# Graph convolution with residual and layer norm: loads behind the first strip held back, and a rearranged last tile

**Profile.** The page is one execution under the profiler, slowest core; times in us unless marked ns, Lnnn a source line. Parts: engine busy times, 40 slices in busy tenths (PEclk is TensorE's granted clock), DMA queues, the critical chain, the costliest instruction groups (busy, mean ns, idle before and its releaser), DMA issues.

```text
span 175.8 us, 2136 instructions
## 1 busy us (share of the span) xinstructions
PE 167.8 (95%) x780; PEld 139.2 (79%) x780; DVE 104.5 (59%) x208; ACT 50.9 (29%) x70; POOL 22.7 (13%) x40
## 2 busy tenths in 40 slices
PE   6979999999999999999999999999999999999970
PEld 6968888888888887777788888888888888888970
DVE  6688997967998538184154637436364363541532
ACT  2144444324443356372171122112211122110000
POOL 1123423412441000000000101011010110100101
PEclk9999999999999999999999999999999999999996
DMA  5999999999943900012011022211312111101011
GB/s 176 405 415 413 410 404 413 401 181 319 406 122 74 297 0 2 0 35 60 0 37 34 0 75 82 85 60 60 119 50 75 60 35 60 60 4 60 2 57 35
DMA packets 8898, 24.53 MB, mean 140 GB/s; under 512 B 1162, under 2 KB 1418, under 8 KB 8888
## 3 DMA queue, kind: packets, MB, share of 16 engines
q1 hardware_dynamic: 8436, 23.68, 39.1%
q10 hardware_dynamic: 452, 0.71, 1.2%
HBM read 20.21 MB, written 2.77 MB: 131 GB/s over the span
## 4 chain that ended last, share of the span: by engine, by line
PE 87%; issue 4%; DMA 3%; DVE 2%; POOL 1%; ACTq 0%; POOLq 0%; ACT 0%; DVEq 0%
PE bank L582 18%; PE bank L580 18%; PE bank L581 18%; PE bank L619 9%; PE bank L624 9%; PE bank L629 9%; DMA AT<-in_adjt 3%; PE bank L587 3%; PE bank L586 3%; ACTq L352 0%; DVE stats L512 0%; DVE xs L509 0%; POOLq L82 0%; POOL power L307 0%; POOL rstd L312 0%
## 5 line engine op out<-in xcount | busy, mean ns | idle before, releaser
L581 PE MATMUL bank<-u_lo,w_hi 128*128 128x512 f32 (+1 forms) x96 | 35.6, 371 | 0.0
L582 PE MATMUL bank<-u_hi,w_lo 128*128 128x512 f32 (+1 forms) x96 | 35.6, 371 | 0.0
L580 PE MATMUL bank<-u_hi,w_hi 128*128 128x512 f32 (+1 forms) x96 | 35.6, 371 | 0.0
L386 ACT ACTIVATE w_hi<-AT 128x640 fp32r<-128x640 f32 (+1 forms) x22 | 15.7, 718 | 51.1 <-PE bank L587 28.3
L509 DVE TENSOR_TENSOR xs<-bank,xs 128x512 f32<-128x512 f32 (+1 forms) x12 | 7.8, 646 | 28.4 <-PE bank L587 28.4
L582 PE MATMUL bank<-v_hi,w_lo 128*128 128x512 f32 (+2 forms) x62 | 23.8, 383 | 0.0
L580 PE MATMUL bank<-v_hi,w_hi 128*128 128x512 f32 (+2 forms) x62 | 23.8, 383 | 0.0
L581 PE MATMUL bank<-v_lo,w_hi 128*128 128x512 f32 (+2 forms) x62 | 23.8, 383 | 0.0
L504 DVE TENSOR_TENSOR w_lo<-AT,w_hi 128x640 fp32r<-128x640 f32 (+1 forms) x22 | 17.4, 793 | 5.3 <-ACT w_hi L386 5.1
L312 POOL TENSOR_TENSOR rstd<-veps,mhalf 128x1 f32<-128x1 f32 (+1 forms) x11 | 6.0, 550 | 111.9 <-DVE veps L524 111.9
L580 PEld LDWEIGHTS bank<-u_hi,w_hi 128*128 128x128 f32 (+1 forms) x96 | 17.3, 181 | 3.2
(11 more groups left out here) (54 smaller groups left out, 179.6 us busy)
## 6 DMA issues: line engine op xcount, KB each, us to landing
AT<-in_adjt SPq DMA_DIRECT2D x9, 677.0 KB, 17.3
xs<-in_x SPq DMA_DIRECT2D x20, 256.0 KB, 5.5
ring_early<-in_adj SPq DMA_DIRECT2D x7, 677.0 KB, 17.1
out<-xs SPq DMA_DIRECT2D x10, 256.0 KB, 2.0
ring_own<-in_adj SPq DMA_DIRECT2D x2, 677.0 KB, 12.0
ring_own<-in_adj SPq DMA_DIRECT2D x2, 256.0 KB, 4.0
AT<-in_adjt ACTq DMA_DIRECT2D x2, 256.0 KB, 4.2
t_hi<-t_hi SPq DMA_DIRECT2D x2, 253.9 KB
```

Source lines behind the costliest of these rows:

```text
L386: nc.scalar.activation(at_part(w_hi, i, h, m), at_source(i, h, m), ACT.Copy).then_inc(h_hi_done, 1)
L580: nc.tensor.matmul(dst, hi, v_high, start=first, stop=False)
L581: nc.tensor.matmul(dst, hi, v_low, start=False, stop=False)
L582: return nc.tensor.matmul(dst, lo, v_high, start=False, stop=last)
```

**Starting point.**

- median of 3 runs: 177.53 us (177.32 to 177.56)
- the profiled execution, its own time: 177.6 us
- span in the profile: 175.8 us
- TensorE busy: 167.8 us (95%)
- VectorE, ScalarE, GpSimd busy: 104.5, 50.9, 22.7 us
- chain that ended last, by engine: TensorE 87%, issue 4%, DMA 3%, VectorE 2%, GpSimd 1%
- `adjt` pieces of 256 KB from ScalarE's queue: the first issued at 0.74 us; 4.2 us from issue to landing (median of two)
- `x` of a full strip, 256 KB: 5.5 us from issue to landing (median of 20)
- DMA traffic, 4 to 10 us: 406 GB/s
- products of the last tile, 74x256: one about every 0.12 us

**Task.**

```python
def adjacent_mat(adj):
    adj = adj + jnp.eye(adj.shape[0], dtype=adj.dtype)
    deg = jnp.sum(adj, axis=1)
    dinv = jnp.where(deg > 0, deg ** (-0.5), 0.0).astype(adj.dtype)
    return dinv[:, None] * adj * dinv[None, :]

m = adjacent_mat((adj + adj.T) * 0.5)
z = x + (adj @ m) @ x
mean = jnp.mean(z, axis=-1, keepdims=True)
var = jnp.var(z, axis=-1, keepdims=True)
out = (z - mean) / jnp.sqrt(var + 1e-5)
```

**Patch.** SyncE waits, after the three pieces of strip 0's `adj`, for the first piece of strip 0's `adjt` before it issues x of strip 0 and everything behind. The factor 0.5 leaves the degree and x (both at once, which leaves the product as it was), strip 0's three partial sums are added by one reduction, and the slots of two buffers are padded. In all tiles epsilon is added to the statistics before they are aggregated, and GpSimd reads the variance directly. In the last tile, ScalarE writes the right half of x into the PSUM bank after one product has opened the sum there, and the products are accumulated on top; the statistics of that half are taken from PSUM. The mean is subtracted while GpSimd computes the power, VectorE doing the left and ScalarE the right half, and each scales its own half. SyncE then issues both stores of the tile, 64 rows first and 10 rows behind them.

```diff
@@ block.sync
             for c, (c0, c1) in enumerate(chunks(0)):
                 sp.dma_start(ring_strip(0, P, c0, c1), adj[0:P, c0:c1]).then_inc(ca_here[c], 16)
+
+            sp.wait_ge(ct_here[0], 16)
             load_x(0)
...
-                p = min(p, SPLIT) if i == T else p
-                sp.dma_start(out[i * P:i * P + p, :], xs[:p, e, :]).then_inc(out_done[e], 16)
+                if i == T:
+                    sp.wait_ge(ln_right, 1)
+                    sp.dma_start(out[i * P:i * P + SPLIT, :], xs[:SPLIT, e, :]).then_inc(out_done[e], 16)
+                    sp.dma_start(out[i * P + SPLIT:N, :], xs[SPLIT:p, e, :]).then_inc(out_done[e], 16)
+                else:
+                    sp.dma_start(out[i * P:i * P + p, :], xs[:p, e, :]).then_inc(out_done[e], 16)
@@ block.gpsimd
-                pool.wait_ge(veps_done, i + 1)
-                nc.gpsimd.tensor_tensor(rstd[:p, e:e + 1], veps[:p, e:e + 1], mhalf[:p, :],
+                pool.wait_ge(mean_done, i + 1)
+                nc.gpsimd.tensor_tensor(rstd[:p, e:e + 1], mv[:p, e, 1:2], mhalf[:p, :],
                                         ALU.pow).then_inc(rstd_done, 1)
+        def last_half(g):
+            return bank[LAST_BANK[g]][:TAIL, g * DH:(g + 1) * DH]
@@ block.scalar
-            act.wait_ge(ln_done, NT)
-            act.dma_start(out[T * P + SPLIT:N, :], xs[SPLIT:TAIL, T % NX, :]).then_inc(out_end, 16)
+            right = xs[:TAIL, T % NX, DH:D]
+            act.wait_ge(res_here[T % NX], res_landed(T))
+            act.wait_ge(begun, 1)
+            nc.scalar.activation(last_half(1), right, ACT.Copy).then_inc(added, 1)
+            act.wait_ge(minus_done, 1)
+            nc.scalar.activation(right, last_half(1), ACT.Identity, bias=minus_mean[:TAIL, :]).then_inc(right_done, 1)
+            act.wait_ge(right_done, 1)
+            act.wait_ge(rstd_done, NT)
+            nc.scalar.activation(right, right, ACT.Copy, scale=rstd[:TAIL, T % 2:T % 2 + 1]).then_inc(ln_right, 1)
@@ block.vector
-                    if d == 0 and c == 1:
-                        dve.wait_ge(s_done, 2)
-                        nc.vector.tensor_scalar(sum01[:, :], sums[:, 0, 0:1], sums[:, 0, 1:2], None,
-                                                ALU.add).then_inc(sum_done, 1)
...
+                    nc.vector.tensor_reduce(deg[:, 0:1], sums[:, 0, :], mybir.AxisListType.X,
+                                            ALU.add).then_inc(deg_done, 1)
...
+            def add_eps(p, g, n):
+                dve.wait_ge(stats_done, n)
+                nc.vector.tensor_scalar(stats[:p, g, 2:3], stats[:p, g, 2:3], EPS * D, None,
+                                        ALU.add).then_inc(eps_done, 1)
+
+            def mean_variance(i, st):
+                dve.wait_ge(eps_done, i + 1)
+                nc.vector.bn_aggr(mv[:rows(i), i % 2, :], st).then_inc(mean_done, 1)
                 dve.wait_ge(mean_done, i + 1)
...
-            dve.wait_ge(res_here[FULL % NX], res_landed(FULL))
-            for g in range(2):
-                dve.wait_ge(last_done, g + 1)
-                add_residual(FULL, bank[LAST_BANK[g]], FULL + g, g * D // 2, (g + 1) * D // 2)
-            normalise(FULL, stats[:TAIL, :, :], NT + 1)
+            dve.wait_ge(res_here[e], res_landed(T))
+            dve.wait_ge(last_done, 1)
+            nc.vector.tensor_tensor(left, last_half(0), left, ALU.add).then_inc(res_done, 1)
+            dve.wait_ge(res_done, NT)
+            nc.vector.bn_stats(stats[:TAIL, 0, :], left).then_inc(stats_done, 1)
+            add_eps(TAIL, 0, NT)
+            dve.wait_ge(last_done, 2)
+            nc.vector.bn_stats(stats[:TAIL, 1, :], last_half(1)).then_inc(stats_done, 1)
+            dve.wait_ge(stats_done, NT + 1)
+            mean_variance(T, stats[:TAIL, :, :])
+            mean = mv[:TAIL, T % 2, 0:1]
+            nc.vector.tensor_scalar(minus_mean[:TAIL, :], mean, -1.0, None, ALU.mult).then_inc(minus_done, 1)
+            nc.vector.tensor_scalar(left, left, mean, None, ALU.subtract).then_inc(left_done, 1)
+            dve.wait_ge(left_done, 1)
+            dve.wait_ge(rstd_done, NT)
+            nc.vector.tensor_scalar(left, left, rstd[:TAIL, T % 2:T % 2 + 1], None, ALU.mult).then_inc(ln_done, 1)
@@ block.tensor
-            for g in range(2):
-                c0, c1 = g * D // 2, (g + 1) * D // 2
-                dst = bank[LAST_BANK[g]][:TAIL, c0:c1]
-                for h in range(2):
-                    half(FULL, h, dst, h == 0, c0, c1)
-                packed_product(dst, FULL * P, TAIL, u_slot(T), False, True, c0, c1).then_inc(last_done, 1)
+            def last_part(g, h):
+                half(FULL, h, last_half(g), g == 0 and h == 0, g * DH, (g + 1) * DH)
...
+            nc.tensor.matmul(last_half(1), slot3(w_hi, FULL, 0, TAIL)[:, 0:TAIL], u_hi[:, 0, DH:D], start=True,
+                             stop=False).then_inc(begun, 1)
+            last_part(0, 0)
+            last_part(0, 1)
+            last_packed(0)
+            pe.wait_ge(added, 1)
+            last_part(1, 0)
+            last_part(1, 1)
+            last_packed(1)
```

More of the change, by code:

```diff
@@ L23, in gcn_residual_layernorm_kernel @@
     RW = N - SW
+    DH = D // 2
     EPS = 1e-5
@@ L30, in gcn_residual_layernorm_kernel @@
     HW2 = 768
-    TW = 1376
+    TW = 1408
+    RP = 384
     SPLIT = 64
@@ L87, in sem @@
             return ctx.enter_context(nc.semaphore(name))
-        w_hi = sb("w_hi", [P, NSLOT * SW], f32r)
-        w_lo = sb("w_lo", [P, NSLOT * SW], f32r)
+        w_hi = sb("w_hi", [P, (NSLOT - 1) * SW + 3 * RP], f32r)
+        w_lo = sb("w_lo", [P, (NSLOT - 1) * SW + 3 * RP], f32r)
         v_hi = sb("v_hi", [P, NT, D], f32r)
@@ L108, in gcn_residual_layernorm_kernel @@
         sums = sb("sums", [P, NT, 3])
-        sum01 = sb("sum01", [P, 1])
         deg = sb("deg", [P, NT])
@@ L116, in gcn_residual_layernorm_kernel @@
         mv = sb("mv", [P, 2, 2])
-        veps = sb("veps", [P, 2])
+        minus_mean = sb("minus_mean", [P, 1])
         rstd = sb("rstd", [P, 2])
@@ L131, in gcn_residual_layernorm_kernel @@
         s_done = sem("s_done")
-        sum_done = sem("sum_done")
         deg_done = sem("deg_done")
@@ L159, in gcn_residual_layernorm_kernel @@
         res_done = sem("res_done")
+        begun = sem("begun")
+        added = sem("added")
         stats_done = sem("stats_done")
+        eps_done = sem("eps_done")
         mean_done = sem("mean_done")
-        veps_done = sem("veps_done")
+        minus_done = sem("minus_done")
+        left_done = sem("left_done")
+        right_done = sem("right_done")
         rstd_done = sem("rstd_done")
         ln_done = sem("ln_done")
+        ln_right = sem("ln_right")
         out_done = [sem(f"out_done{e}") for e in range(NX)]
-        out_end = sem("out_end")
         block = ctx.enter_context(nc.Block())
@@ L199, in slot2 @@
         def slot2(w, k):
-            at = (NSLOT - 1) * SW + (k % 3) * RW
+            at = (NSLOT - 1) * SW + (k % 3) * RP
             return w[:, at:at + RW]
@@ L284, in _ @@
             for e in range(NX):
-                sp.wait_ge(out_done[e], 16 * x_uses(e))
-            sp.wait_ge(out_end, 16)
+                sp.wait_ge(out_done[e], 16 * x_uses(e) + (16 if e == T % NX else 0))
         @block.gpsimd
@@ L357, in x_high @@
                 act.wait_ge(x_here[e], x_landed(d))
-                nc.scalar.activation(v_hi[:p, k, :], xs[:p, e, :], ACT.Copy, scale=0.5).then_inc(x_hi_done, 1)
+                nc.scalar.activation(v_hi[:p, k, :], xs[:p, e, :], ACT.Copy).then_inc(x_hi_done, 1)
             def w_high(d):
@@ L445, in degree @@
                 if d == 0:
-                    dve.wait_ge(sum_done, 1)
-                    first, second = sum01[:, :], sums[:, 0, 2:3]
-                else:
-                    first, second = sums[:p, k, 0:1], sums[:p, k, 1:2]
-                nc.vector.tensor_scalar(deg[:p, k:k + 1], first, second, 0.5, ALU.add,
-                                        ALU.mult).then_inc(deg_done, 1)
+                    nc.vector.tensor_reduce(deg[:, 0:1], sums[:, 0, :], mybir.AxisListType.X,
+                                            ALU.add).then_inc(deg_done, 1)
+                else:
+                    nc.vector.tensor_tensor(deg[:p, k:k + 1], sums[:p, k, 0:1], sums[:p, k, 1:2],
+                                            ALU.add).then_inc(deg_done, 1)
                 dve.wait_ge(deg_done, d + 1)
@@ L459, in x_low @@
                 dve.wait_ge(x_hi_done, d + 1)
-                nc.vector.scalar_tensor_tensor(v_lo[:p, k, :], xs[:p, e, :], 0.5, words(v_hi[:p, k, :]),
-                                               ALU.mult, ALU.subtract).then_inc(x_lo_done, 1)
+                nc.vector.tensor_tensor(v_lo[:p, k, :], xs[:p, e, :], words(v_hi[:p, k, :]),
+                                        ALU.subtract).then_inc(x_lo_done, 1)
             def inverse(d):
@@ L505, in at_low @@
                                         ALU.subtract).then_inc(h_lo_done, 1)
```

(51 more changed lines are left out.)

**Forecast.** TensorE runs almost without a gap, so time can only be won ahead of its first product and behind its last. 0.75 + 0.36 = 1.1 us, so 177.53 falls to 176.4 us, range 175.6 to 177.0.

**Effect.** The edit hardly moved the run time (+0.45%).

| | before | after |
|---|---|---|
| median | 177.47 us (177.23 to 177.68) | 178.39 us (177.47 to 181.36) |
| ratio | | 1.0045, 95% interval 1.0034 to 1.0056 |
| profiled execution, span | 175.8 us | 176.9 us |

The change makes the kernel slower by 0.8 to 0.9 us. The ratio leaves disturbed runs out, the median does not.

What follows compares the result with a forecast made beforehand.

Steps and rivals of the forecast that it cites:

- strip 1 would keep up: Start of the kernel: TensorE would not wait at strip 1, with some 0.4 us of slack and VectorE moving earlier too.
- The rival in the prediction: Strip 1 lands later by the whole hold, about 2.8 us, delaying TensorE by 2.4: 179.6 us; chance of slower 0.04.
- The gain at the start: Ahead of TensorE's first product: strip 0's last transposed piece gets more bandwidth while x is held back, winning 0.75 us.
- The end: Behind TensorE's last product: the changes to the last tile win 0.36 us net.
- add and epsilon out of the chain: Last tile: the add of the last half (0.46 us) and the epsilon step (0.22 us) leave the chain.
- the last scaling in halves: Last tile: halving the last scaling over two engines wins perhaps 0.1 us.
- the extra product: Last tile: one added 256-column product costs about 0.12 us.
- the second store on one queue: Last tile: the ten-row store, issued behind the first on the same queue (issue 0.54 us), is charged 0.3 us.

**Why the prediction was wrong.**

It said 176.4 us, a gain of 0.75 at the start and 0.36 at the end; measured was 178.39 us for 177.47, a loss of 0.9.

**The main cause: the hold itself.** The wait in front of the load of x, added alone to the kernel before, took 179.42 us for 177.44; taken out of the changed kernel, it left 176.60 us. The step that failed was that strip 1 would keep up, with some 0.4 us of slack, since VectorE, which sets its pace, moves earlier too. VectorE did not set its pace any more: the sum of strip 1 waited 1.77 us for its transposed rows and started at 13.33 us (11.52 before), TensorE entered strip 1 at 16.75 us for 15.39, and was 1.95 us late by strip 2.

The prediction treated the hold as a change of order among bytes that flow at an unchanged rate. But the load of x, issued at 4.72 us, and what came behind it met a queue whose strip 0 was nearly through by 6.0 us, and the rate fell from about 380 to 149 GB/s and needed until about 11.4 us to come back for good. Strip 1's transposed rows land in 16 parts: the eighth came at 11.41 us (10.49 before), the last at 13.20 (10.82 before). So the load was about 0.9 us late as a whole, and its slowest parts 1.5 us more. A load counts as landed when its slowest part has landed. The Trainium skill, "DMA: Bandwidth & Descriptors", section "Why a DMA increments its semaphore by 16 and not by 1", says that a load runs on up to 16 transfer engines that finish independently and that the semaphore counts them. The trace agrees: the 16 steps of that semaphore lie between 11.24 and 13.20 us, and the sum starts 0.13 us behind the last.

The rival in the prediction, strip 1 later by the whole hold (179.6 us), had the right place and the wrong rule: in the changed kernel, holds that end at 3.8, 4.35, 4.7, 5.9 and 6.1 us gave 176.29, 178.34, 178.39, 177.27 and 177.72 us, so the loss does not grow with the hold. In their traces the last part of strip 1's transposed rows landed at 10.85, 12.44, 13.20, 11.93 and 12.33 us, and the first to the last part lay 1.7 and 2.0 us apart with the holds to 4.35 and 4.7, 0.3 to 0.5 with the others. Why the refill is uneven in these two cases was not settled.

**The gain at the start was mis-sized, and the late x took it away.** The prediction took 0.75 us from letting strip 0's last piece go ahead of x. In the changed kernel the third sum, which waits for that piece, started at 7.13 us for 7.54, 0.41 earlier. Over the traces of all runs that issue that piece as the kernel before does, it starts at 7.11 to 7.21 us with a hold, however long, and at 7.24 to 7.57 without: the hold is worth 0.1 to 0.4 us there, not 0.75. In the changed kernel x came 1.0 us later (its split starts at 8.66 instead of 7.64) and took the gain away: first product at 9.83 for 9.87. With strip 0's last piece put ahead of x in the same queue and no wait, two traces show the first product at 9.15 and 9.66 us, and the kernels took 176.29 and 176.34 us, not clearly less than without that order.

**A term that the prediction left out: the padding.** It was told of as padding and given no time. Alone it took 176.86 us for 177.44. Weights that start 128 bytes past a multiple of 256, between loads that do not, cost 14 ns a load: in the kernel before these are the low weights of the tail, 20 loads or about 0.28 us. Strips of pass 2 in slots at 1320 and 2640 bytes took 2.08 to 2.10 us, and 2.04 with padded slots, 0.30 us in all. The Trainium skill, "SBUF — State Buffer", section "Operand start alignment", says that its rule on element-aligned starts is about legality, not speed, and that its runs timed nothing. The runs here add a cost in time.

**The end was right.** Predicted was 0.36; the last tile with the order of epsilon and the unscaled degrees alone took 177.13 us for 177.44. In the traces of the kernels before and after, the end behind the last product is 0.43 us shorter and one product of 0.12 is added, which leaves the same 0.31. The terms: add and epsilon out of the chain 0.64 us (predicted 0.68); the last scaling in halves lost 0.07 instead of winning 0.1, as ScalarE's half of 256 columns took 0.51 us where VectorE's 512 had taken 0.54, and began 0.65 us behind the start of the power instead of 0.59; the extra product 0.12; the second store on one queue 0.14 instead of 0.3 (2.84 us from the first store's issue to the end of the span for 2.70).

**What to carry to other kernels.**

A wait that holds loads back gained nothing here: the shortest hold (to 3.8 us) measured as no hold at all (ratios to the kernel before of 0.9955 and 0.9952), and 0.5 us more of it (4.35) cost 2 us. Putting the load that should go first ahead in the same queue at least cost nothing. Before trusting that a later stage keeps up, read which engine or load sets its pace and how much slack each has, not only the one that waits last today, and read of a load when its slowest part lands. When a change moves buffers or pads them, work out where weights start modulo 256 bytes and give that a term of its own: 14 ns a load is 2.6 us in this kernel when a third of the loads are misplaced (179.17 us, in one run, for 176.60).

**What the runs showed of the hardware that was not expected.**

- The cost of holding loads back is not monotonic: 176.29 us with the hold ending at 3.8 us, 178.39 at 4.7, 177.27 at 5.9 (where traffic falls to 31 GB/s and is back at 300 GB/s 0.6 us later).
- One late part out of 16 is enough: with the wait alone in the kernel before, 15 parts of strip 1's transposed rows had landed by 11.45 us and the last at 13.17, and the sum that needs them started at 13.30.
- A load of weights that starts 128 bytes past a multiple of 256 cost 14 ns, shared between the product before it and its own (396 and 397 ns for 389); 256 past a multiple of 512 cost nothing (176.37 us). With 74-column weights and 256 streamed columns, steps of 296 bytes cost nothing either.
- ScalarE took 0.51 us to scale 74x256 elements, VectorE 0.35.
